# Selective-scan block with routed feed-forward on eight cores: issue slots of transposes, convolutions and the projection of B moved

### What is the reference?

```python
def attn(hidden_states, ...):                       # per sequence: 1024 x 128
    h = layernorm(hidden_states) * norm_w + norm_b
    x, z = split(h @ in_proj_w.T, 2)                # 256 channels each
    x = silu(causal_conv(x, conv_w, 4 taps) + conv_b)
    dt, Bm, Cm = split(x @ x_proj_w.T, [64, 80])    # 16 states
    dt = softplus(dt @ dt_proj_w.T + dt_proj_b)
    A = -exp(A_log)
    for t in tokens:                                # the scan
        hstate = exp(dt[t][:, None] * A) * hstate + (dt[t] * x[t])[:, None] * Bm[t][None, :]
        y[t] = einsum('dn,n->d', hstate, Cm[t])
    return ((y + x * D) * silu(z)) @ out_proj_w.T + hidden_states

x1 = layernorm(x + attn(x))
xm = three-tap mix of x1 over tokens
scores = tanh(xm @ Wo1 + bo1) @ Wo2 + bo2           # 9 paths
y = the path of the highest score of (xm @ W1[p] + b1[p]) @ W2[p] + b2[p]
out = layernorm(x1 + layernorm_with_gamma_beta(x1 + y))
```

### What was edited?

Five places in the table of half steps. The transposes of the normalised tokens (chunks 2 and 3) are issued two half steps sooner, their copy by ScalarE one sooner; the first half of the convolution (chunks 2 to 4) two sooner, the second one sooner, so that the sum of states of one unit now lies between the halves; the projection of B (chunks 1 to 4) three later. No instruction is added or removed. No other places are moved.

```diff
-BEFORE = dict(TRANSPOSE=-24, PROJ_XA=-21, PROJ_XB=-21, SILU=-19, PROJ_DBL=-19, PROJ_DT=-18, POOL_SOFT=-13,
-              PROJ_Z=-13, PROJ_B=-7, XD=-19, PARTS=-16, Z_ACT=-12, TR_ACT=-24)
+BEFORE = dict(TRANSPOSE=-26, PROJ_XA=-23, PROJ_XB=-22, SILU=-19, PROJ_DBL=-19, PROJ_DT=-18, POOL_SOFT=-13,
+              PROJ_Z=-13, PROJ_B=-4, XD=-19, PARTS=-16, Z_ACT=-12, TR_ACT=-25)
```

### What does the profiler show before the change?

One profiled execution on the slowest core, in us unless ns is written; L12 is line 12 of the kernel. 1 busy time (PEld: TensorE's weight loads), 2 busy tenths in 40 slices (PEclk: granted clock), 3 DMA queues, 4 the chain that ended last, 5 costly groups with the idle time before them and its releaser, 6 DMA issues.

```text
span 178.8 us, 2627 instructions; the slowest of 8 cores (174.5 to 178.8 us)
## 1 busy us (share of the span) xinstructions
PE 137.3 (77%) x784; PEld 82.0 (46%) x784; DVE 132.5 (74%) x237; ACT 130.3 (73%) x296; POOL 124.1 (69%) x101
## 2 busy tenths in 40 slices
PE   6799974979746399859199828997596998899750
PEld 2145862548433138436056513663181585548530
DVE  5176289595557999856999884999988889955433
ACT  3515797985998768798598999366968559846932
POOL 0308623689659889999999999999998938501000
PEclk9999999656996756996759995699858699958985
DMA  4700748389949792029894002366000001000110
GB/s 43 235 8 4 176 76 223 119 184 216 224 107 226 183 228 52 0 66 157 201 231 95 0 5 39 87 104 131 14 0 0 4 0 29 2 4 1 43 31 15
DMA packets 10000, 15.91 MB, mean 89 GB/s; under 512 B 2561, under 2 KB 7297, under 8 KB 9986
## 3 DMA queue, kind: packets, MB, share of 16 engines
q1 hardware_dynamic: 9986, 15.75, 38.9%
HBM read 13.15 MB, written 2.59 MB: 88 GB/s over the span
## 4 chain that ended last, share of the span: by engine, by line
POOL 46%; issue 25%; PE 9%; DMA 6%; DVE 5%; ACT 5%; SPq 1%; POOLq 0%; DVEq 0%
POOL yc L1090 27%; POOL st L1069 14%; DMA head<-in_head 3%; POOL duv L1101 3%; DMA bc_rep<-bc_rows 2%; POOL w1m L1144 1%; POOL x1b L1150 1%; DVE st L1204 1%; PE dec L725 1%; DVE st L1232 1%; PE by_bank L564 1%; DVE hn L1172 1%; PE by_bank L725 1%; DMA bc_rows<-xd 1%; PE bank L512 1%
## 5 line engine op out<-in xcount | busy, mean ns | idle before, releaser
L1232 DVE TENSOR_TENSOR_SCAN st<-dec,st 128x996 f32<-128x996 f32 (+2 forms) x40 | 73.8, 1859 | 12.0 <-ACT dec L896 11.8
L1090 POOL TENSOR_TENSOR yc<-st,bc_rep 128x992 f32<-128x992 f32 (+2 forms) x39 | 69.7, 1797 | 15.2 <-DVE st L1232 15.2
L896 ACT ACTIVATE dec<-dt_rep,head 128x248 f32<-128x248 f32 (+2 forms) x156 | 59.1, 421 | 10.3 <-DVE st L1232 10.2
L1069 POOL TENSOR_TENSOR st<-du_rep,bc_rep 128x992 f32<-128x992 f32 (+2 forms) x18 | 35.5, 1974 | 0.0
L596 PE MATMUL by_bank<-yc,mid 128*32 128x248 f32 (+2 forms) x320 | 26.4, 417 | 6.5 <-POOL yc L1090 6.5
L1215 DVE TENSOR_TENSOR st<-du_rep,by_bank 128x992 f32<-128x992 f32 (+2 forms) x18 | 18.1, 1004 | 2.5 <-DMA du_rep<-du_rows 2.1
L596 PEld LDWEIGHTS by_bank<-yc,mid 128*32 128x32 f32 x320 | 7.7, 120 | 18.5 <-POOL yc L1090 10.4
L502 PE MATMUL bank<-ht,wcx 128*128 128x248 f32 (+1 forms) x64 | 16.1, 415 | 0.0
L502 PEld LDWEIGHTS bank<-ht,wcx 128*128 128x128 f32 x64 | 13.2, 230 | 3.3 <-issue 1.6
L905 ACT ACTIVATE rs<-mv,eps 128x2 f32<-128x2 f32 (+2 forms) x14 | 4.1, 293 | 10.6 <-DVE mv L1165 5.5
L623 PE MATMUL bank<-head,x 128*128 128x128 f32 x8 | 2.3, 352 | 8.6 <-DVE x L1260 8.3
(11 more groups left out here) (172 smaller groups left out, 238.5 us busy)
## 6 DMA issues: line engine op xcount, KB each, us to landing
dt_rep<-dt_rows SPq DMA_DIRECT2D x24, 124.0 KB, 3.9
du_rep<-du_rows SPq DMA_DIRECT2D x24, 124.0 KB, 4.1
bc_rep<-bc_rows SPq DMA_DIRECT2D x12, 186.0 KB, 4.6
tail<-in_tail SPq DMA_DIRECT2D x1, 800.0 KB, 5.4
dt_rows<-dtv SPq DMA_DIRECT2D x6, 124.0 KB, 2.6
du_rows<-duv SPq DMA_DIRECT2D x6, 124.0 KB, 2.3
bc_rep<-bc_rows SPq DMA_DIRECT2D x4, 156.0 KB, 3.6
dt_rep<-dt_rows SPq DMA_DIRECT2D x8, 62.0 KB, 2.3
```

Source lines behind the costliest of these rows:

```text
L896: last = activate(cols[:, j, 1:], times[:, j, :], ACT.Exp, scale=a_cols[:, J * k + j, n:n + 1])
L1069: tt(segments(s)[:, :, 1:], replicas(du_rep, c)[:, :, k, :], bc_of(c)[:, 0, n, :].unsqueeze(1).broadcast_to([P, J, CH[c]]), ALU.mult).then ...
L1090: tt(products_of(s), segments(s)[:, :, 1:], bc_of(c)[:, 1, n, :].unsqueeze(1).broadcast_to([P, J, CH[c]]), ALU.mult).then_inc(cmul_done, 1)
L1232: nc.vector.tensor_tensor_scan(states, dec[s % 2][:, 0:size], states, 0.0, ALU.mult, ALU.add).then_inc(scan_done, 1)
```

### How long did it take before?

| | before |
|---|---|
| time, median of 3 runs | 180.55 us (180.46 to 181.0) |
| profiled execution, its own time | 180.62 us |
| span of its slowest core (core 5) | 178.8 us |
| spans of the eight cores | 174.5 to 178.8 us |
| PE busy | 137.3 us (77%) |
| VectorE (DVE) busy | 132.5 us (74%) |
| ScalarE (ACT) busy | 130.3 us (73%) |
| GpSimd (POOL) busy | 124.1 us (69%) |
| GpSimd in the chain that ended last | 46% |

### What happened to the run time?

Faster: a run takes 1.1% less time than it did.

With the change the kernel takes 178.77 us (median of 4 runs, 177.94 to 178.88) against 180.57 us: ratio 0.9889, 95% interval 0.9858 to 0.9919, so 1.1% faster. The same change timed once more gave 0.9892 (0.9859 to 0.9924). The time lies under the forecast range.

A forecast was written before the change was run, and what follows sets the result against it. The prediction took GpSimd to bound the middle, 63 to 135 us, so only its earlier waits could give time. Terms -0.8 + 0.3 + 0.4 = -0.1 us gave 180.4 us, no change, range 179.0 to 181.8 us.

The forecast's parts named there:

- What GpSimd bounds: From 63 to 135 us GpSimd has no idle time; earlier TensorE work pays only at its waits of 1.92 and 1.33 us.
- The first boundary: Chunks 1 and 2: convolution 1.5 us sooner, SiLU about 44.0 us, B at 46.1 us; 0.8 us won at GpSimd's waits.
- GpSimd's first wait: GpSimd's 1.92 us wait for scans before 52.08 us, claimed to stay.
- its second: GpSimd's 1.33 us wait before 63.10 us, claimed to lose about 0.8 us behind decays 1.0 us sooner.
- The second boundary: Before chunk 2: late B idles VectorE about 1.5 us, GpSimd has under 1 us to spare; 0.3 us charged.
- the charge of 0.4 us: Before chunk 4: B's four matmuls, about 0.6 us, sit ahead of scores VectorE waits for, delaying GpSimd; 0.4 us lost.
- The step that failed: Whole kernel: the sum -0.8 + 0.3 + 0.4 = -0.1 us holds no term for a changed TensorE clock.
- The case for faster: Waits hide behind GpSimd; the 1.0 us at the SiLU and 1.16 us TensorE stand are won: 179.0 us; faster, chance 0.37.
- the 1.16 us that TensorE stood: TensorE's stand ahead of the projection of B before the change, 1.16 us, counted as won if the kernel came out faster.

### Why was the prediction wrong?

I had forecast no change, 180.4 us, from three terms: 0.8 us won at the first boundary, 0.3 us lost at the second, 0.4 us lost before chunk 4. Measured were 178.77 us against 180.57 us.

**What GpSimd bounds.** I said that GpSimd has no idle time between 63 and 135 us, so that only its waits ahead of that can give something. The first half held before the change; the second did not, since about 1 us was won behind 135 us as well.

**The first boundary, right in the main and near in size.** I said that the convolution of chunk 2 would start 1.5 us sooner and its SiLU come at 44.0 us instead of 45.0, that the projection of B for chunk 1 would be ready at about 46.1 us, where VectorE could use it at 43.71, and that GpSimd's first wait would stay and its second lose 0.8 us. The convolution started 2.5 us sooner, the SiLU came at 44.03 us, and VectorE's product at 45.73 us after standing 2.54 us for B. The product with C of unit 8, behind the first wait, stayed at 52.1 us, but the wait now stands one step sooner and is longer (1.55 + 1.92 us became 0.28 + 3.69 us); the second shrank from 1.33 to 0.41 us. That makes 0.4 us on the slowest cores of the two profiles. Over all profiled kernels with both halves of the swap at this boundary (40 cores) the way up to the states saved after unit 15 took 48.8 us, and 49.6 us over those with neither (32 cores); between cores alike in clock the difference is 0.5 to 0.8 us. With the first boundary alone changed the kernel was 0.64% faster (0.38 to 0.90%).

**The second boundary, mis-sized.** I charged 0.3 us because B for chunk 2 also comes late. VectorE stood 0.6 to 1.3 us for it, and GpSimd still had work in hand: it saved the states after unit 15 without any wait. The cost was nil. It would have been real with the projections of B moved and the convolutions left: then VectorE stood 3.10 us on one core, GpSimd waited 0.8 to 1.8 us before those states, and that kernel was not faster (1.0025). The convolutions moved alone gave nothing either (0.9994). The two moves form one swap.

**Before chunk 4, the charge of 0.4 us not borne out.** I charged it because the projection of B for chunk 4 now sits ahead of the scores. GpSimd's wait before the states saved after unit 31, none on five of six cores before the change, is indeed 0.3 to 1.3 us on all eight after it, and the stage from unit 15 to unit 31 takes 59.7 to 60.0 us instead of 59.1. But the move of that projection does not make the wait. With the projections of B alone moved, the four cores that were low only from 131 or 132 us on did not wait, and the four that were low from 124 to 126 us on waited 0.73 to 0.75 us; with the first boundary alone changed, where the projection for chunk 4 stays at its old place, six of eight cores waited 0.7 to 1.4 us. By and large the wait goes with where the clock is low. That some time was lost there, as forecast, is luck.

**The step that failed: TensorE's matmuls taken as equally fast in both kernels.** The sum ended at about 136 us, as if all behind it would only shift. In fact the stages behind the states saved after unit 31, whose instructions were not touched, shrank from 21.1 + 6.4 = 27.5 us to 25.6 us (whole change; 25.6 us again in its second profile). What set them is TensorE's granted clock. Over the 82 cores of all profiles that were not held at a granted clock of 0.81:

| | cores | time |
|---|---|---|
| low for under 3 us within 135 to 148 us: unit 31 to last product with C | 40 | 19.1 to 19.4 us |
| low for over 7 us there | 11 | 22.2 to 22.3 us |
| low for under 1 us within 152 to 161 us: last product to last x1 + beta | 50 | 4.9 us |
| low for over 5.5 us there | 19 | 6.5 to 6.8 us |

The cores between these bounds took 19.4 to 22.3 us (31) and 6.1 to 6.8 us (13).

Of the 1.9 us the first 0.8 to 0.9 us are no gain for the whole: what the stage behind unit 31 won, the stage ahead of it lost, and the two together took 80.2 us before and 80.0 and 80.2 us after the change. What remains is the last stage, from the last product with C to the last sum x1 + beta: 6.4 us before, 5.3 and 5.4 us after.

Before the change the clock stood at 1.2 GHz for 4.4 us of the eight from 136 to 144 us, where the masks and the projection of the output set VectorE's pace, and for 5.3 us from 152 to 161 us, where TensorE ends the chain. After it: 2.6 and 1.0 us, and in the second profile 2.0 and 1.4 us. In exchange it is low for 3.4 to 3.9 us between 96 and 104 us, where it was never low; there GpSimd has 3.7 us of work of its own in hand and little waits for TensorE. The traces suggest how: with the last convolution done some 2 us sooner, TensorE stands 1.1 to 2.3 us for its SiLU near 97 us (0.57 us on all six cores read before), at a point where it used to convolve, and the clock falls at 96 to 104 us in place of 105 to 108 us. The later falls and rises come sooner too: the low stretch that ended at 139 to 143 us on all six cores (on one after a break) ends at 133 to 136 us on three cores of eight, and on three of six in the second profile. That these idle microseconds move the clock is argued from the order of events and not shown.

**The main cause** is thus double. Somewhat more than half of the 1.1% is the swap at the first boundary, which shortens waits (alone: 0.64% faster). The rest comes with the later boundaries (alone: 0.42% faster, 0.11 to 0.72%), where GpSimd had no wait to lose, and it shows in the last stage, where TensorE runs the same matmuls at 2.4 instead of 1.2 GHz: 4.9 us on 31 of 38 cores in the five profiles of kernels with all of the later boundaries changed, and on 19 of 44 in the other six. By the means of the cores the two parts are 0.5 to 0.8 us and 1.0 to 1.1 us, together an estimate of 1.5 to 1.9 us for the 1.80 us measured.

One more run shows how little it takes to lose this, but not by which way. The whole change plus eight matmuls of 124 columns that nobody reads, in TensorE's queue near 92 us, was no faster than the kernel before (0.9997, 0.9964 to 1.0031). TensorE was low until 141 to 145 us on five of eight cores, and the stage behind unit 31 took 22.2 to 22.3 us there; but the added 1.8 us of work also held up a projection that ScalarE stood 2.7 to 4.1 us for (0.9 to 2.4 us without it), and GpSimd waited 0.2 to 1.1 us before the states saved after unit 27. The last stage kept its gain (5.1 us).

The Trainium skill, page "TensorE: Matmul & The Clock Gate", Part 1, says that the throttled state is the default, that activity lifts it, and that this gate has two levels, 1.2 and 2.4 GHz. The traces agree with the levels: four matmuls of 512 bf16 columns in the tail took 1.82 us on core 5 before the change, at a granted clock of 0.50, and 1.04 us on core 7 after it, at 1.00.

The case for faster came out for half of its reason. It was priced at 179.0 us, close to the measured time, though the two amounts named for it, 1.0 us at the SiLU and the 1.16 us that TensorE stood, give 178.4 us when taken from 180.55; 179.1 us comes out only with the charges of 0.3 and 0.4 us kept, and neither cost was shown. The first boundary gave less than that case wanted, and what closed the gap was the clock, which it did not contain. That it lies near is luck.

What stays open: which of the later moves places the clock so well. The projection of B for chunk 4 alone showed no gain (0.9985, 0.9957 to 1.0014), and the whole change with that projection's work done once more at its old place kept the gain (0.9871). The convolution of chunk 4 with the projection for chunk 3 moves the clock to nearly the same places but, alone, loses 2.1 us ahead of unit 31 (61.2 against 59.1 us) of the 2.7 us that it wins behind, 0.9989 in all. That the later boundaries won through the clock is read from the cores' records, one profiled execution of each kernel, and not shown by holding the clock fixed, which was not tried.

### What carries over to other kernels?

Before summing waits, look up the granted clock in the stages where TensorE sets the end, on every core, and price them at both levels: here that is 1.8 us in the last stage alone, as much as the whole change. Kernels that differed by one or two microseconds of TensorE's work near 95 us had their low stretches at other places 30 to 60 us later, and time was won or lost there. Then read the stages together: what one stage seems to win by an earlier low stretch, the one ahead of it may have paid. Work that nobody reads is not neutral either; in an in-order queue it stands ahead of something that others wait for. And when a late producer and a long block share one in-order queue, test the two moves together: each alone gave nothing or less here.

### What did the runs show of the hardware?

The low stretches come at nearly the same time on many cores of one run, but not on all: with the whole change and two matmuls that nobody reads at the old place of the projection of B for chunk 4, six of eight cores are low from 124 to 126 us to 135 or 136 us and then stay at full clock until 165 us, and two have another pattern.

In three of the profiles two cores stood at a granted clock of 0.81 or less from about 42 us on while the two others of their die did not; on these the last stage took 5.6 us, between 4.9 and 6.7. The Trainium skill, page "TensorE: Matmul & The Clock Gate", Part 1, describes a limit of 13/16 = 0.81 that takes the whole die; here it took two cores of a die's four.
